# Splitting the eight channel chunks of a tanh recurrence into three and five between two interleaved chains

**Profiler page.** The page is one execution under the profiler, slowest core; times in us unless marked ns, Lnnn a source line. Parts: engine busy times, 40 slices in busy tenths (PEclk is TensorE's granted clock), DMA queues, the critical chain, the costliest instruction groups (busy, mean ns, idle before and its releaser), DMA issues.

```text
span 3377.0 us, 68450 instructions; the slowest of 8 cores (3367.7 to 3377.0 us)
## 1 busy us (share of the span) xinstructions
PE 2064.6 (61%) x10273; PEld 1128.7 (33%) x10273; DVE 2896.9 (86%) x21619; ACT 2357.0 (70%) x18953; POOL 54.7 (2%) x147
## 2 busy tenths in 40 slices
PE   5666754566655666665666666666666666666542
PEld 3434432333333333333333333333333333333210
DVE  8888888999999999998888888888888888888876
ACT  7888866667666776666677666666666766666665
POOL 0000000000000000000000000000000000000000
PEclk6776655778777777776778888888888788877765
DMA  5455423544444444444445454444454544444321
GB/s 182 153 176 156 141 82 87 138 137 145 132 134 127 144 132 139 131 143 127 126 132 154 135 156 133 147 147 141 151 147 135 157 137 152 147 129 150 107 79 35
DMA packets 282407, 455.96 MB, mean 135 GB/s; under 512 B 31718, under 2 KB 163046, under 8 KB 277868
## 3 DMA queue, kind: packets, MB, share of 16 engines
q1 hardware_dynamic: 280812, 449.49, 43.3%
q0 software_dynamic: 1152, 2.10, 0.5%
HBM read 394.83 MB, written 58.72 MB: 134 GB/s over the span
## 4 chain that ended last, share of the span: by engine, by line
DVE 68%; ACT 27%; issue 3%; PE 2%; DMA 0%; SPq 0%; ACTq 0%; DVEq 0%
DVE pk L757 41%; ACT pk L882 18%; DVE pk L777 5%; DVE pk L788 5%; ACT d L910 3%; DVE xnq L594 3%; DVE stq L582 3%; ACT stage L892 2%; ACT h_odd L926 1%; DVE pk L664 1%; DVE pk L644 1%; DVE zb L670 1%; DVE raw L651 1%; DVE qb L677 1%; DVE hsT L634 1%
## 5 line engine op out<-in xcount | busy, mean ns | idle before, releaser
L882 ACT ACTIVATE pk<-pk 128x4 f32<-128x4 f32 x16126 | 1860.5, 159 | 980.7 <-DVE pk L757 980.0
L757 DVE TENSOR_TENSOR_SCAN pk<-pk,d 128x8 f32<-128x8 f32 x16126 | 2054.0, 173 | 456.2 <-ACT pk L882 383.6
L1062 PE MATMUL pk<-xfT,w1r 128*128 128x256 bf16 x4096 | 696.0, 327 | 988.5 <-ACT h_odd L926 479.3
L1062 PEld LDWEIGHTS pk<-xfT,w1r 128*128 128x128 bf16 x4096 | 434.9, 113 | 1287.6 <-issue 1172.2
L1034 PE MATMUL pk<-xsT,wb_sb 128*128 128x256 bf16 x1984 | 328.0, 320 | 0.0
L1080 PE MATMUL pk<-w2r,h_odd 128*128 128x512 bf16 x1024 | 300.7, 430 | 6.1 <-DMA w2r<-s_d 6.1
L777 DVE TENSOR_TENSOR pk<-pk,al 128x128 f32<-128x128 f32 x1024 | 288.6, 282 | 0.0
L788 DVE TENSOR_TENSOR pk<-pk,b_sb 128x128 f32<-128x128 f32 x1024 | 288.6, 282 | 0.0
L910 ACT ACTIVATE d<-pk 128x86 f32<-128x86 f32 x744 | 230.0, 309 | 3.3 <-PE pk L1034 3.3
L1034 PEld LDWEIGHTS pk<-xsT,wb_sb 128*128 128x128 bf16 x1984 | 200.8, 112 | 85.3 <-issue 22.7
L594 DVE TENSOR_SCALAR xnq<-xq,mvq,rsq 128x128 bf16<-128x128 f32 x512 | 169.2, 332 | 0.9 <-POOL rsq L555 0.9
(11 more groups left out here) (83 smaller groups left out, 1394.8 us busy)
## 6 DMA issues: line engine op xcount, KB each, us to landing
w1r<-s_d SPq DMA_DIRECT2D x512, 256.0 KB, 3.2
w2r<-s_d SPq DMA_DIRECT2D x1024, 128.0 KB, 3.2
raw<-w SPq DMA_DIRECT2D x32, 1024.0 KB, 8.0
xq<-xp SPq DMA_DIRECT2D x32, 512.0 KB, 4.4
s_d<-stage SPq DMA_DIRECT2D x64, 256.0 KB, 6.5
xq<-xm SPq DMA_DIRECT2D x32, 512.0 KB, 4.1
q_d<-qb SPq DMA_DIRECT2D x64, 256.0 KB, 2.2
raw<-xm SPq DMA_DIRECT2D x32, 512.0 KB, 5.0
```

Of the source, the lines that this page charges most:

```text
L757: i = vector.tensor_tensor_scan(out=u_ps[bk][t % 8], data0=h_in, data1=d1s, initial=0.0, op0=ALU.mult, op1=ALU.add)
L882: i = scalar.activation(out=h_out, in_=u_rd[bk][t % 8], func=AF.Tanh)
L1062: i = tensor.matmul(out=f1_ps[g % 2], lhsT=w1r[g % 3][:, 128 * dc:128 * (dc + 1)], rhs=xfT[i_ % 2][:, 256 * dc:256 * (dc + 1)], start=(dc ...
```

**Old kernel.**

| what | value |
|---|---|
| time, median of 3 runs | 3392.12 us (3390.29 to 3392.29) |
| profiled execution, its own time | 3378.54 us |
| span of the profiled core | 3377.0 us |
| spans of all 8 cores | 3367.7 to 3377.0 us |
| VectorE (DVE) busy | 2896.9 us, 86% |
| ScalarE (ACT) busy | 2357.0 us, 70% |
| TensorE (PE) busy | 2064.6 us, 61% |
| chain that ended last | DVE 68%, ACT 27%, issue 3%, PE 2% |
| scans, L757 | first starts at 25.8 us, last at 3368.3 us; 153/168/270 ns min/median/max |
| GELU of 128 columns, L926 | mean 273 ns |

**Reference program.**

```python
def step(h, bx_t):                       # 8192 positions x 4 sequences
    h = jnp.tanh(A * h + bx_t)           # h: 1024 channels
    return (h, h)

xn = _layernorm(x)
Bx = einsum('bld,ed->ble', xn, W_B) + b_B
_, hs = jax.lax.scan(step, h0, swapaxes(Bx, 0, 1))
s  = einsum('lbd,ed->lbe', hs, W_C) + b_C
g  = silu(binarized_ffn(xn, w1, b1, w2, b2))      # 1024 -> 4096 (gelu) -> 1024
x  = x + s * g
```

**Patch.**

`CN` holds the number of chunks of each chain, `CB` the first chunk of each. The chain whose scan goes first (w = 0) now has chunks 0 to 2 (6 scan columns, 3 tanh columns), the other chunks 3 to 7 (10 scan columns, 5 tanh columns). The slots in the PSUM banks are laid out again to hold either chain, the clears of the banks cover 320 columns instead of 256, and the copies that collect h for the product with W_C take three or five chunks.

```diff
+CN = (3, 5)
+CB = (0, 3)
...
-        u_ps = [[bank[w][:, 8 * p:8 * (p + 1)] for p in range(8)] for w in range(3)]
-        h_ps = [[bank[w][:, 64 + 8 * p:64 + 8 * (p + 1)] for p in range(32)] for w in range(3)]
-        h_all = [bank[w][:, 64:320].rearrange("p (t c k) -> p t c k", c=4, k=2)[:, :, :, 1] for w in range(3)]
+        u_ps = [[[bank[b][:, 10 * p:10 * p + 2 * CN[w]] for p in range(8)] for w in range(2)] for b in range(3)]
+        h_ps = [[[bank[b][:, 96 + 2 * CN[w] * p:96 + 2 * CN[w] * (p + 1)] for p in range(32)] for w in range(2)]
+                for b in range(3)]
+        h_all = [[bank[b][:, 96:96 + 64 * CN[w]].rearrange("p (t c k) -> p t c k", c=CN[w], k=2)[:, :, :, 1]
+                  for w in range(2)] for b in range(3)]
...
-                if n in (0, 4):
-                    i._wait_ge(s_h[n // 4], R0)
+                if n in CB:
+                    i._wait_ge(s_h[CB.index(n)], R0)
...
-                    out=hsT[j % 2].rearrange("p (c t) -> p c t", c=DC)[:, 4 * w:4 * w + 4, o:o + cnt],
-                    in_=h_all[bk][:, p:p + cnt, :].rearrange("p t c -> p c t"))
+                    out=hsT[j % 2].rearrange("p (c t) -> p c t", c=DC)[:, CB[w]:CB[w] + CN[w], o:o + cnt],
+                    in_=h_all[bk][w][:, p:p + cnt, :].rearrange("p t c -> p c t"))
...
-                vector.memset(bank[w][:, 64:320], 0.0).then_inc(s_pre, 1)
+                vector.memset(bank[w][:, 96:416], 0.0).then_inc(s_pre, 1)
...
-                    d1s = d1[:, 16 * sl + 8 * w:16 * sl + 8 * w + 8]
+                    cs = slice(2 * CB[w], 2 * (CB[w] + CN[w]))
+                    d1s = d1[:, 16 * sl:16 * (sl + 1)][:, cs]
...
                         i = vector.tensor_tensor_scan(
-                            out=u_ps[bk][t % 8], data0=h_in, data1=d1s,
+                            out=u_ps[bk][w][t % 8], data0=h_in, data1=d1s,
                             initial=0.0, op0=ALU.mult, op1=ALU.add)
...
-                    i = scalar.activation(out=h_out, in_=u_rd[bk][t % 8], func=AF.Tanh)
+                    i = scalar.activation(out=h_out, in_=u_rd[bk][w][t % 8], func=AF.Tanh)
```

More of the change, by code:

```diff
@@ L375, in build_nc @@
         bank = [pk[0].ap(), pk[7].ap(), pk[6].ap()]
-        u_ps = [[bank[w][:, 8 * p:8 * (p + 1)] for p in range(8)] for w in range(3)]
-        u_rd = [[pairs(u_ps[w][p]) for p in range(8)] for w in range(3)]
-        h_ps = [[bank[w][:, 64 + 8 * p:64 + 8 * (p + 1)] for p in range(32)] for w in range(3)]
-        h_wr = [[pairs(h_ps[w][p]) for p in range(32)] for w in range(3)]
-        h_all = [bank[w][:, 64:320].rearrange("p (t c k) -> p t c k", c=4, k=2)[:, :, :, 1] for w in range(3)]
+        u_ps = [[[bank[b][:, 10 * p:10 * p + 2 * CN[w]] for p in range(8)] for w in range(2)] for b in range(3)]
+        u_rd = [[[pairs(u_ps[b][w][p]) for p in range(8)] for w in range(2)] for b in range(3)]
+        h_ps = [[[bank[b][:, 96 + 2 * CN[w] * p:96 + 2 * CN[w] * (p + 1)] for p in range(32)] for w in range(2)]
+                for b in range(3)]
+        h_wr = [[[pairs(h_ps[b][w][p]) for p in range(32)] for w in range(2)] for b in range(3)]
+        h_all = [[bank[b][:, 96:96 + 64 * CN[w]].rearrange("p (t c k) -> p t c k", c=CN[w], k=2)[:, :, :, 1]
+                  for w in range(2)] for b in range(3)]
         f1_ps = [pk[1 + p].ap()[:, 0:256] for p in range(2)]
@@ L752, in _ @@
                         if t < HALF:
-                            h_in = h_ps[w][t % 8]
+                            h_in = h_ps[w][w][t % 8]
                         else:
                             hb, hp = SEG[w][t - 1]
-                            h_in = h_ps[hb][hp]
+                            h_in = h_ps[hb][w][hp]
                         i = vector.tensor_tensor_scan(
-                            out=u_ps[bk][t % 8], data0=h_in, data1=d1s,
+                            out=u_ps[bk][w][t % 8], data0=h_in, data1=d1s,
                             initial=0.0, op0=ALU.mult, op1=ALU.add)
@@ L762, in _ @@
                         i = vector.tensor_tensor_scan(
-                            out=u_ps[bk][t % 8], data0=(amtab if t == HALF else atab)[:, 8 * w:8 * w + 8], data1=d1s,
+                            out=u_ps[bk][w][t % 8], data0=(amtab if t == HALF else atab)[:, cs], data1=d1s,
                             initial=0.0, op0=ALU.mult, op1=ALU.add)
@@ L817, in _ @@
                     vector.wait_ge(s_eq, 4 * NLN)
-                    vector.memset(bank[2][:, 64:320], 0.0).then_inc(s_clr, 1)
+                    vector.memset(bank[2][:, 96:416], 0.0).then_inc(s_clr, 1)
                 if t == R0 + 15:
@@ L876, in _ @@
                     if t < HALF - 1:
-                        h_out = h_wr[w][(t + 1) % 8]
+                        h_out = h_wr[w][w][(t + 1) % 8]
                     elif t < R0:
-                        h_out = d1r[:, (t + 1) % RING, 4 * w:4 * w + 4, 0]
+                        h_out = d1r[:, (t + 1) % RING, CB[w]:CB[w] + CN[w], 0]
                     else:
-                        h_out = h_wr[bk][SEG[w][t][1]]
-                    i = scalar.activation(out=h_out, in_=u_rd[bk][t % 8], func=AF.Tanh)
+                        h_out = h_wr[bk][w][SEG[w][t][1]]
+                    i = scalar.activation(out=h_out, in_=u_rd[bk][w][t % 8], func=AF.Tanh)
                     i._wait_ge(s_u[w], t + 1)
```

**Effect.** The kernel now needs 0.93% more time.

The changed kernel took 3422.28 us (median of 4 runs, 3421.13 to 3422.56) beside 3391.2 us for the kernel before: a ratio of 1.0093, 95% interval 1.0082 to 1.0105. The prediction was 3354 us. The two profiled executions lie 44 us apart (3378.54 and 3422.56 us). No profile shows where the other 13 us of the 3391 us runs went, so the size of the loss is 31 us by the timed runs and 44 us by the profiles. Either way it is a loss of 0.9 to 1.3%.

The account below looks back on a forecast made before the run. The prediction took the first chain's loop latency, 181 + 34 + 159 + 34 = 408 ns, to set the step. Cutting it by 4.6 ns over 8192 steps saves 38 us, giving 3354 us, between 3333 and 3380.

Parts of the forecast that it names:

- The latency of the loop scan, tanh, scan: Where the change acts, this latency alone sets the pace: 0.40 to 0.41 us a step, with or without a filler instruction.
- The first chain's loop: Scan, tanh and two hand-overs of the chain that goes first: predicted to fall 3 to 5 ns, from 408 to 403 to 405.
- The scan's column cost: VectorE time per scan column: 1.06 ns estimated from a cast, up to twice that because each result feeds the next.
- The tanh's: Time per tanh column: about 0.9 ns, with one column taken from the first chain's tanh.
- the second chain's slack: Second scan held back by its place behind the first: loop of 392 ns, some 16 ns of slack, rising to 395 to 397.
- The rival that came true: Second chain's slack only apparent: its loop is 408 ns too and becomes 412 to 413, about 3430 us; slower had chance 0.09.

**Why the prediction was wrong.**

**The cause of the loss.** The step lasts as long as the longer of the two chains' loops, and with three and five chunks that is the loop of the five: scan 185 ns, hand-over 34 (the time from the end of one instruction's record in the profile to the start of the one that waited for it), tanh 161, hand-over 33, together 413 ns, where both loops had been 407 to 408 ns with four chunks each. Between first and last scan the profiles show 413.6 ns a step after and 408.0 before, over 8192 steps 45 us; the spans of the two profiles differ by 44 us, the timed runs by 31 us (3422.28 and 3391.2 us).

**What was right.** The latency of the loop scan, tanh, scan sets the pace, not the engines' busy time. The first chain's loop did become shorter: its scan, where nothing held it, fell from 181 to 178 ns, and in steps without a filler (a short piece of other work) on VectorE the median step of that chain is 404 ns on the slowest core and 400 to 404 over the eight, for a predicted 403 to 405. In the other steps the filler held it, and it had to keep the other chain's pace. The scan's column cost was right too: scans of 6, 8 and 10 columns that stand free take 178, 181 and 185 ns, about 1.8 ns a column, within the predicted 1.06 to twice that. The tanh's was not: three columns showed 158 to 159 ns and four the same, so the column taken away saved nothing where 0.9 ns was predicted, and five showed 159 to 161.

**The step that failed.** The prediction took the second chain's slack from its records: "the second scan is held back by its place behind the first and has some 16 ns of slack", because its record was 165 ns where the first scan's was 181. The record was short because of where the scan stood, not because it was faster. Right behind another scan (90 ns), the record of a second scan starts later and is shorter by nearly the same amount: 51 ns after its tanh instead of 33, 165 ns long instead of 181, so it ends 216 ns after its tanh, a free one 214. Its own loop was 181 + 34 + 158 + 33 = 406 ns, so the slack was 1 to 2 ns of a step of 407 to 408, not 16. With the first chain cut to three chunks and the second left at four (one chunk left out of the recurrence), the time was 3374 us beside 3377 us before, a ratio of 0.9991 (0.9982 to 1.0001), and the second scan's record grew to 181 ns with no column added. With both chains at three chunks (two left out) it was 3336 us, a ratio of 0.9879 (0.9865 to 0.9894). In these runs the time fell only when both chains got shorter.

**The rival that came true.** The prediction had named it, "its scan's shorter record hiding a later start", with 412 to 413 ns and about 3430 us, but at a chance of 9%. The trace of the kernel before could have settled it: on another core the second scan often stood 0.11 to 0.12 us behind the first, there took 181 ns like the first, and the loop was 406.6 ns, no shorter than the step.

**What it was not.** The new layout of the slots costs nothing: with four chunks in each chain and the new layout the kernel took 3376.64 us beside 3376.81 us (ratio 1.000, 0.9991 to 1.0009). Nor is it the place of the long chain: with five chunks in the first chain and three in the second it took 3422.65 us, the same as the other way round. More time on the busy engines is not the cause either: VectorE's share rose from 86% to 92% with the same number of instructions, because the two scans overlap less and the second's records are longer; with five chunks first and three second it was 85%, and the time was the same.

**What stays open.** The 13 us by which the kernel before took longer in the timed runs beside the change (3391 us) than in its profiled execution (3378.54 us) are in no trace. The changed kernel was not timed again beside the runs of 3377 us; the split turned round was, and lost 46 us there (3422.65 beside 3376.81 us).

**What to carry to other kernels.**

Here two chains alternate on the same engines and each waits for itself: the step was the longer loop, so the uneven split cost as much as the longer chain grew, and the shorter chain's gain was lost. Slack is not read from the length of a record that stands right behind another: add the record to the wait ahead of it, from the release (here the end of the tanh) to the end of the scan, and compare that: 51 + 165 = 216 ns against 33 + 181 = 214 ns shows two chains that are equal. Real slack shows in the same sum: with five chunks first and three second, the second scan had 62 + 158 = 220 ns where a free scan of its size has about 210. Or look on the other cores, or in other stretches of the trace, for the same instruction standing free.

**What the runs showed of the hardware.**

A VectorE record's length depends on its neighbour. The scan of eight columns shows 165 ns when it starts 90 ns after another scan, later than its tanh alone would let it, and 181 ns when it starts 100 ns or more after it; the scan of six columns 158 to 163 ns right behind and 178 ns free. A scan held by a filler shows a shorter record too (166 for 178 ns, medians on the slowest core of the changed kernel). The hand-overs of free scans and tanhs were 31 to 35 ns in both directions (medians), in every kernel here.

The Trainium skill, page "Perfetto Trace Analysis", section "DVE / Act Engine Instruction", says that such a record runs from the start of execution in the engine to the acknowledge of the last write, so that the read ahead of it and the travel of the semaphore lie outside. The traces are in keeping with it: 31 to 33 ns (medians) lie between a tanh's record and that of a free scan that waited for it, and no run here splits them into read and travel. Why a record gets shorter behind a neighbour, and which part of it goes missing, no run here shows either.
